# Value product of causal linear attention in 64x64 tiles around the next scores, and a bias pass read from PSUM

### What does this kernel compute?

```python
def step(carry, qkv):                      # causal linear attention, one position
    kv, ksum = carry
    qt, kt, vt = qkv                       # q and k behind elu(q @ proj) + 1
    kv = kv + kt[..., :, None] * vt[..., None, :]
    ksum = ksum + kt
    num = jnp.einsum('bhd,bhde->bhe', qt, kv)
    den = jnp.einsum('bhd,bhd->bh', qt, ksum) + EPS
    return ((kv, ksum), num / den[..., None])
...
out = jnp.moveaxis(out, 0, 1).reshape(B, S, H * D)
return out @ Wo
...
lat = layernorm(latents, ln_l_w, ln_l_b)   # cross attention
```

### What does the change do?

The values of a head and a sequence come from three 64x64 tiles in place of two products of 128 keys by 64 queries. The two tiles whose keys are in the half that all queries see come ahead of the next scores, the third, whose keys only the late queries see, behind them; it adds to what is in PSUM. The two heads of a sequence now share a PSUM bank, and even and odd sequences have a bank each. The third tiles wait for a semaphore that the last early tile sets; the waits for both masks and for the last normalisation now stand ahead of the early tiles. The first pass over the latents' low part writes over its PSUM bank in place of an SBUF tile, and the second reads it there.

```diff
-            on = asb("a_on", [128, 2, GB, 2, HD])
+            on = asb("a_on", [128, 2, 2, GB // 2, 2, HD])
...
+            TO_EARLY = [b % 2 for b in range(GB)]
...
-                    def scores(p, i, begin=False):
-                        pe.wait_ge(fq_done, i + 1)
-                        pe.wait_ge(fk_done, i + 1)
-                        if begin:
-                            pe.wait_ge(misc_free, N_PRO)
-                            pe.wait_ge(unseen_zeroed, 2)
-                        else:
-                            pe.wait_ge(mask_done, 2 * i)
-                        pe.sem_inc(scores_begun, 1)
+                    def scores(p, i):
                         for b in range(GB):
...
                                 if b == GB - 1:
                                     mm.then_inc(a_done, 1)
-                    def values(p, i, begin):
-                        if not begin:
-                            pe.wait_ge(norm_done, i)
+                    def value_tile(p, h, b, keys, queries, to, start, stop):
+                        at = (2 * (b // 2) + h) * (HD + 1)
+                        return pe.matmul(PS[S_HALVES[to], B_O + b % 2, at:at + HD + 1],
+                                         am[S_HALVES[keys], p % 2, h, b, S_HALVES[queries]],
+                                         v[S_HALVES[keys], b, 2 * p + h, :], start=start, stop=stop)
+                    def early_values(p):
                         for h in range(2):
-                            pe.wait_ge(mask_done, 2 * i + 1 + h)
                             for b in range(GB):
-                                for r in S_HALVES:
-                                    mm = pe.matmul(PS[r, B_O + h, b * (HD + 1):(b + 1) * (HD + 1)],
-                                                   am[:, p % 2, h, b, r], v[:, b, 2 * p + h, :], start=True, stop=True)
+                                early = b % 2
+                                to = TO_EARLY[b]
+                                first = h == 0 and b < 2
+                                value_tile(p, h, b, early, early, to, first, h == 1 and b >= 2)
+                                mm = value_tile(p, h, b, early, 1 - early, 1 - to, first, False)
+                        mm.then_inc(early_done, 1)
+                    def late_values(p):
+                        for h in range(2):
+                            for b in range(GB):
+                                late = 1 - b % 2
+                                mm = value_tile(p, h, b, late, late, 1 - TO_EARLY[b], False, h == 1 and b >= 2)
                         mm.then_inc(av_done, 1)
+                    def tiles(p, i, this, following, begin=False):
+                        if following:
+                            pe.wait_ge(fq_done, i + 2)
+                            pe.wait_ge(fk_done, i + 2)
+                            if not this:
+                                pe.wait_ge(misc_free, N_PRO)
+                                pe.wait_ge(unseen_zeroed, 2)
+                        if this:
+                            if not begin:
+                                pe.wait_ge(norm_done, i)
+                            pe.wait_ge(mask_done, 2 * (i + 1))
+                        pe.sem_inc(tiles_begun, 1)
+                        if this:
+                            early_values(p)
+                        if following:
+                            scores((p + 1) % NP, i + 1)
+                        if this:
+                            pe.wait_ge(early_done, i + 1)
+                            pe.sem_inc(tiles_begun, 1)
+                            late_values(p)
...
-                            if one:
-                                scores((p + 1) % NP, u + 1)
                             if p == 0:
                                 pe.wait_ge(misc_free, use(g, first, last, "v0"))
                             if p == GB:
                                 pe.wait_ge(misc_free, use(g, first, last, "v3") + 1)
-                            values(p, u, first and p == 0)
+                            tiles(p, u, True, one, first and p == 0)
                     pe.wait_ge(consts, 2)
...
-                    scores(0, 0, True)
+                    tiles(NP - 1, -1, False, True)
...
-                        o = PS[:, B_O:B_O + 2, 0:GB * (HD + 1)].rearrange("s h (b e) -> s h b e", e=HD + 1)
+                        o = PS[:, B_O:B_O + 2, 0:GB * (HD + 1)].rearrange("s e (c x) -> s e c x", x=HD + 1)
...
-                        dve.tensor_tensor(on[:, p % 2].rearrange("s b h d -> s h b d"), o[:, :, :, 0:HD],
+                        dve.tensor_tensor(on[:, p % 2].rearrange("s e c h d -> s e (c h) d"), o[:, :, :, 0:HD],
...
                     def lat_lo_step(n):
                         dve.wait_ge(lathi_done, n)
-                        dve.scalar_tensor_tensor(lat_t[:], PS[:, P_TB, :], lnl_w_sb[:], lat_hi[:].bitcast(F32),
+                        dve.scalar_tensor_tensor(PS[:, P_TB, :], PS[:, P_TB, :], lnl_w_sb[:], lat_hi[:].bitcast(F32),
                                                  ALU.mult, ALU.subtract).then_inc(latt_done, 1)
                         dve.wait_ge(latt_done, n)
-                        dve.tensor_scalar(lat_lo[:], lat_t[:], lnl_b_sb[:], None, ALU.add).then_inc(lat_done, 1)
+                        dve.tensor_scalar(lat_lo[:], PS[:, P_TB, :], lnl_b_sb[:], None, ALU.add).then_inc(lat_done, 1)
```

More of the change, by code:

```diff
@@ L201, in decoder_layer @@
         causal_set, unseen_zeroed = sem("causal_set"), sem("unseen_zeroed")
-        scores_begun = sem("scores_begun")
+        tiles_begun = sem("tiles_begun")
         t_mm, t_cp = sem("t_mm"), sem("t_cp")
@@ L273, in decoder_layer @@
             a_done, mask_done = asem("a_done"), asem("mask_done")
-            av_done, norm_done = asem("av_done"), asem("norm_done")
+            early_done, av_done, norm_done = asem("early_done"), asem("av_done"), asem("norm_done")
             den_done, rden_done = asem("den_done"), asem("rden_done")
@@ L445, in ot_transposes @@
                             mm = pe.transpose(PS[:, B_OT, b * S:(b + 1) * S],
-                                              on[:, p % 2, b, :, :].rearrange("s h d -> s (h d)"), ident[:])
+                                              on[:, p % 2, b % 2, b // 2, :, :].rearrange("s h d -> s (h d)"), ident[:])
                         mm.then_inc(ot_done, 1)
@@ L865, in decoder_layer @@
             ctn_hi, ctn_lo = bsb("b_ctn_hi", [D, GC], F32R), bsb("b_ctn_lo", [D, GC], F32R)
-            lat_t = bsb("b_lat_t", [D, W])
             lat_hi, lat_lo = bsb("b_lat_hi", [D, W], F32R), bsb("b_lat_lo", [D, W], F32R)
```

### Where does the old version spend its time?

The page is one execution under the profiler, slowest core; times in us unless marked ns, Lnnn a source line. Parts: engine busy times, 40 slices in busy tenths (PEclk is TensorE's granted clock), DMA queues, the critical chain, the costliest instruction groups (busy, mean ns, idle before and its releaser), DMA issues. The chain is left out here.

```text
span 1433.2 us, 42842 instructions
## 1 busy us (share of the span) xinstructions
PE 1398.0 (98%) x16141; PEld 1184.8 (83%) x16141; DVE 1036.4 (72%) x2486; ACT 1026.9 (72%) x2066; POOL 440.1 (31%) x333
## 2 busy tenths in 40 slices
PE   8999999999999999999979999999999999999996
PEld 7788888888888888888758888888889888888884
DVE  5877777777767777777756777777777877777763
ACT  6777776767776777767647777777777777777772
POOL 2222222222222222222324344343333433324321
PEclk9999999999999999999989999999999999999997
DMA  9200000000000000000001101111111111110110
GB/s 237 73 3 0 0 0 0 0 0 0 0 0 0 0 0 0 0 0 0 2 19 32 37 30 43 37 37 36 37 32 34 38 41 37 36 34 27 43 38 21
DMA packets 35583, 35.90 MB, mean 25 GB/s; under 512 B 3739, under 2 KB 24155, under 8 KB 35547
## 3 DMA queue, kind: packets, MB, share of 16 engines
q1 hardware_dynamic: 35387, 35.37, 8.7%
q10 hardware_dynamic: 160, 0.03, 0.0%
HBM read 11.01 MB, written 4.19 MB: 11 GB/s over the span
## 5 line engine op out<-in xcount | busy, mean ns | idle before, releaser
L694 POOL TENSOR_TENSOR a_fq<-a_e_q,a_r_q 128x512 f32<-128x512 f32 x128 | 165.0, 1289 | 507.8 <-ACT a_e_q L572 507.8
L985 POOL TENSOR_TENSOR b_e<-b_e,b_rsum 128x1232 f32<-128x1232 f32 x64 | 144.1, 2252 | 434.9 <-DVE b_rsum L1363 434.9
L569 ACT ACTIVATE a_r_q<-PS 128x512 f32<-128x512 f32 x128 | 76.7, 599 | 189.8 <-PE PS L344 189.8
L750 DVE TENSOR_TENSOR a_ot_lo<-PS,a_ot_hi 128x512 fp32r<-128x512 f32 x128 | 88.5, 691 | 163.6 <-ACT a_ot_hi L591 163.6
L1198 ACT ACTIVATE b_pt<-PS 77x512 f32<-77x512 f32 x256 | 138.1, 590 | 42.4 <-PE PS L1090 41.5
L732 DVE TENSOR_TENSOR a_am<-PS,causal 128x512 f32<-128x512 f32 x256 | 164.1, 683 | 0.1
L436 PE MATMUL PS<-a_v,a_am 128*64 128x65 f32 x4096 | 147.8, 225 | 0.4 <-DVE a_on L745 0.3
L1341 DVE TENSOR_TENSOR b_g_lo<-PS,b_g_hi 128x308 fp32r<-128x308 f32 x256 | 112.3, 475 | 44.9 <-ACT b_g_hi L1198 44.2
L1348 DVE TENSOR_TENSOR b_ot_lo<-PS,b_ot_hi 128x512 fp32r<-128x512 f32 x128 | 82.3, 684 | 82.7 <-ACT b_ot_hi L1198 82.7
L436 PEld LDWEIGHTS PS<-a_v,a_am 128*64 128x64 f32 x4096 | 129.9, 138 | 11.6 <-DVE a_on L745 0.8
L1090 PE MATMUL PS<-ident,b_e 128*77 128x128 f32 x1024 | 134.1, 274 | 0.4 <-ACT b_pt L1198 0.3
(11 more groups left out here) (197 smaller groups left out, 3570.9 us busy)
## 6 DMA issues: line engine op xcount, KB each, us to landing
b_v<-b_v_rows SPq DMA_DIRECT2D x64, 154.0 KB
b_v<-b_v_rows SPq DMA_DIRECT2D x32, 104.0 KB
b_v<-b_v_rows SPq DMA_DIRECT2D x32, 102.0 KB
CX<-in_ctx SPq DMA_DIRECT2D x1, 2464.0 KB
out_x<-X SPq DMA_DIRECT2D x16, 128.0 KB, 1.9
out_x<-X SPq DMA_DIRECT2D x32, 64.0 KB, 2.1
b_v<-b_v_rows SPq DMA_DIRECT2D x32, 52.0 KB
b_v<-b_v_rows SPq DMA_DIRECT2D x32, 50.0 KB
```

The costliest lines, as they stand in the source:

```text
L694: pool.tensor_tensor(fq[:, p % 2], e_q[:], r_q[:], ALU.add).then_inc(fq_done, 1)
L985: pool.tensor_tensor(rows, rows, rsum[:].broadcast_to([128, GB * QH, C]), ALU.mult)\
```

### How long did it take before?

| What | Value |
|---|---|
| time, median of 3 runs | 1434.59 us (1433.27 to 1435.24) |
| the profiled execution's own time | 1435.21 us |
| its span | 1433.2 us |
| TensorE matmuls, busy | 1398.0 us (98%), 16141 instructions |
| TensorE weight loads, busy | 1184.8 us (83%) |
| VectorE, busy | 1036.4 us (72%) |
| ScalarE, busy | 1026.9 us (72%) |
| GpSimd, busy | 440.1 us (31%) |
| values, matmuls (L436) | 147.8 us, 4096 of 225 ns |
| scores, matmuls (L424) | 115.4 us, 4096 of 250 ns |
| mean granted TensorE clock | 0.991 of full speed |

### What happened to the run time?

Run time went down by 1.6%.

| What | before | after |
|---|---|---|
| time, median of 4 runs | 1434.91 us (1433.27 to 1439.53) | 1412.59 us (1412.23 to 1414.39) |
| ratio to before, 95% interval | | 0.9842 (0.9818 to 0.9866) |
| span of the profiled execution | 1433.2 us | 1410.4 us |
| TensorE matmuls, busy | 1398.0 us, 16141 records | 1371.2 us, 18189 records |
| values, busy | 147.8 us | 171.5 us |

The kernel is 22.3 us faster, 1.6%. The profile lists each fp32 product of scores and values twice: 24 value tiles of a step stand as 48 records, the 16 products of before as 32. What the text calls records are these.

A forecast was written before the change was run, and what follows sets the result against it. TensorE was taken to bound both stages (98% busy). About nothing from the first stage (-14 to +11 us) and 6 us saved in the second gave 1428 us, range 1408 to 1450.

The forecast's parts named there:

- Both of its terms: First stage: about nothing, between -14 and +11 us over 128 steps; second stage's bias pass: 6 us saved.
- The columns: First-stage values: no columns off the busiest quarters; two of four still take 16 products, the other two 8.
- The sum of a step: First stage: early tiles, scores, late tiles, last switch and semaphore total 1.8 to 2.0 us, against 1.91.
- the switch between scores and values: First stage: this switch of tiling goes, so scores keep about 0.7 of their 0.83 us.
- the last switch and the new semaphore: First stage: 0.1 to 0.15 us added to the sum of a step.
- Early tiles: First-stage values: bound by issue of load and product, 20 ns or less each, 0.5 to 0.65 us for 32.
- The late tiles: First-stage values: 16 at the pace of the old values, at most 0.54 us, put at 0.48.
- The scores: First stage: keep about 0.7 of their 0.83 us.
- The forecast's way to a slower end: First-stage values: 48 pairs issue-bound at 26 ns, 1.25 us against 1.08; 1450 us; chance of slower 0.29.
- The gain of the bias pass: Second stage: from PSUM about 740 ns against 1378; saves about 0.4 us in each of 15 groups, 6 us.
- The one gap of TensorE: Second stage: gap from 987.68 to 988.24, 0.56 us where a product takes about 0.14, sizes the bias pass's saving.

### Why was the prediction right in direction and a third of the size?

The forecast was 1428 us, 6 to 7 us faster; 22.3 us came. Both of its terms were too small, that of the first stage by the most: it was put at about nothing and gave 13 to 14 us. The measured time, 1412.59 us, lies near the fast end of the stated range, 1408 to 1450.

**The main cause.** About 13 to 14 us come from the first stage, because scores and values now use the array in one tiling of 64x64. Before, TensorE went from 64x64 tiles for the scores to 128x64 for the values, and the scores took 0.83 us up to the first value product; with the values in 64x64 tiles behind the same scores they took 0.72 us. In the kernel after, behind the early tiles, they take 0.67 us. These other 0.05 us hang on what stands ahead of the scores: with a full-array product put between early tiles and scores it was 0.72 us again, with four small tiles in its place 0.67. Together that is the 0.15 us of a step, 0.145 on average over the loop. Moving every wait ahead of the scores, with the old tiles, left the 0.83 us as it was (1437.93 us against 1435.18). The full-array product, which adds two switches, cost 0.42 us a step more than the four small tiles, its own weight load included; 0.11 us of that lie ahead of it, in the first of the two switches. The Trainium skill says in "TensorEngine Tiling (Array Packing)" (Key Properties) that a change of the tiling mode, as against the tile, drains the engine. The 0.83 and 0.72 us agree; whether it is that, or a larger tile that waits for its quarters of the array, no run here separates.

**The second cause.** The other 8 to 10 us come from the second stage. The bias pass from SBUF waited for GpSimd's multiplication and took 1378 ns in 14 of 16 groups; from PSUM it takes 751. With that alone changed the kernel took 1426.81 us, 8.4 us less.

**The columns: right.** The forecast said that the busiest quarters of the array keep their 16 products of 65 columns (16 records, each product standing as two), so that leaving the zeros out saves no time by itself. The values took 1.08 us before and 0.52 + 0.57 us after, and with the zeros multiplied again the late part took 0.58 us.

**The sum of a step: wrong, and the step that failed.** The forecast named the switch between scores and values as saved, 0.13 us, and then added 0.1 to 0.15 us for "the last switch and the new semaphore", so that the sum of early tiles, scores and late tiles came to 1.8 to 2.0 us, against 1.91: "about nothing". It was 1.76 us. Early tiles, 0.5 to 0.65 us forecast, took 0.52: the 20 ns a record read off the scores were an upper bound, and 16 ns was the pace. The late tiles were put at 0.48 us, and the 0.1 to 0.15 us for switch and semaphore added on top, 0.58 to 0.63 us; both together were 0.57. The scores were put at 0.7 us and took 0.67. So the switch that goes was priced about right, and the terms that cancelled it in the sum were each put too high. The forecast's way to a slower end, 26 ns for each of 48 records, did not come either.

**The gain of the bias pass: wrong in size.** The forecast took the cause as open and the saving as 0.4 us a group in 15 groups, the gap of TensorE ahead of one product (0.56 us less the 0.14 us at which the products ahead of it followed one another), 6 us. It was right that something held the pass up, and that from PSUM it takes about 0.75 us. But the pass was short in the first two groups and long in 14, where it became 627 ns shorter: 8.8 us, less some 0.5 us in the first two groups, where it became longer. For it alone 8.4 us were measured, and the groups followed one another 0.56 us closer. The one gap of TensorE was no bound, since TensorE was not all that counted in this stage: in the two groups looked at the chain of waits ran through ScalarE and VectorE for some 9 us of the 42, with the bias pass in it.

**What came back.** Of 127 times 0.145 us, 18 us, the last residual of the first stage shows 12.8. In the last two steps TensorE waited 1.61, 0.78 and 0.17 us, where it had waited 0.38 and 0.34, and the stretch behind the loop is 1.2 us longer. The residual that closes the first group stood 1.0 us later; over the runs here it stood anywhere from 95.0 to 101.2 us, so this is not put down to the change.

### What carries over to other kernels?

Count the changes of tiling in a TensorE stretch as well as its columns: a product that is given the tiling of its neighbours can be worth 0.1 us a time with no column saved. Tiles that must wait for one another need other work between them; with the early tiles moved right ahead of the late ones the wait took 0.3 us a step, and the kernel ended 22 us slower than before the change. An elementwise pass that takes far longer than its neighbours of the same size should be laid beside the other engines' timelines, and where the chain of waits runs through it, it gives back most of its excess (0.56 of 0.63 us a group here), not only the idle time of the one product behind it. Before such an excess is multiplied by the number of groups, count the groups that have it.

### What did the runs show of the hardware that was not expected?

In fp32, 32 records of 65 columns on the four quarters of the array started in 0.52 us, 16 ns each with their weight loads; 16 on two quarters took 0.57 us with the switch behind them.

Two of the edited programs, the one with a full-array product in each step and the one that multiplied the zeros again, moved 145 and 148 packets in the instruction queue against 25 to 29 in the others. TensorE idled 3.3 to 3.9 us at each of the 13 returns to the start of the first stage's loop, and with the zeros the granted clock was then 0.50 over 2.7 us. That cost more (5.0 us each time with the zeros) than anything that was changed in the step. Length alone does not explain it: the program with four small tiles in each step is longer than the one with a single full-array product, and only the second fetched like this. The Trainium skill's "Runtime: NRT & Kernel Launch" (Instruction fetch mechanics) says that a branch to code which is no longer held waits for a fetch. That fits the place of the idle time. Why these two programs and not the others stays open.
